# Windowed attention: scores and masked maxima issued six heads ahead of the turning, with three row buffers borrowed from a weight buffer

## The edit

Scores and maxima are issued six heads ahead instead of three, and there are six buffers for masked rows and maxima. Three of the six row buffers are new places in the buffer that later holds the first expert's down weights, so the load of these weights moves from tile 18 to behind the last exponential, and only the last third of that buffer is cleared at the start. The scores still have three banks (`SR`), and ScalarE still takes the exponential of head s+2 in step s.

```diff
     SR = 3
+    AHEAD = 6
...
-            pool.memset(env.raw_d0[:, :, :], 0.0).then_inc(raw_cleared, 1)
+            pool.memset(env.raw_d0[:, MC - 1, :], 0.0).then_inc(raw_cleared, 1)
...
-        sm = [sb(f"a_sm{i}", [P, W]) for i in range(SR)]
-        nmax = [sb(f"a_nmax{i}", [P, 1]) for i in range(SR)]
+        spare_rows = env.raw_d0[:, 0:MC - 1, :].rearrange("p c n -> p (c n)")
+        sm = [sb(f"a_sm{i}", [P, W]) for i in range(AHEAD - 3)] + [spare_rows[:, i * W:(i + 1) * W] for i in range(3)]
+        nmax = [sb(f"a_nmax{i}", [P, 1]) for i in range(AHEAD)]
...
-                if BT <= u < BT + 3:
+                if BT <= u < BT + 2:
...
                     first_weights(sp, u - BT)
+            sp.wait_ge(p_ready, N)
+            first_weights(sp, 2)
...
-            for s in range(SR):
+            for s in range(AHEAD):
                 score(s)
             for s in STEPS:
-                if s + SR < N:
-                    score(s + SR)
+                if s + AHEAD < N:
+                    score(s + AHEAD)
                 if s < N:
                     turn(s)
...
-                act.activation(pr[half][:, h % HH, :], sm[s % SR][:, :], ACT.Exp, bias=nmax[s % SR][:, :],
+                act.activation(pr[half][:, h % HH, :], sm[s % AHEAD][:, :], ACT.Exp, bias=nmax[s % AHEAD][:, :],
...
             def top(s):
                 u = s // NH
-                if s >= SR:
-                    dve.wait_ge(p_ready, s - SR + 1)
+                if s >= AHEAD:
+                    dve.wait_ge(p_ready, s - AHEAD + 1)
...
-                dve.tensor_tensor_reduce(out=sm[s % SR][:, :], in0=psS[s % SR][:, PERSIST:2 * KW], in1=m[:, :],
+                dve.tensor_tensor_reduce(out=sm[s % AHEAD][:, :], in0=psS[s % SR][:, PERSIST:2 * KW], in1=m[:, :],
                                          scale=-SCALE, scalar=3.0e38, op0=ALU.add, op1=ALU.min,
-                                         accum_out=nmax[s % SR][:, :]).then_inc(s_used, 1)
+                                         accum_out=nmax[s % AHEAD][:, :]).then_inc(s_used, 1)
...
-            for s in range(SR):
+            for s in range(AHEAD):
                 top(s)
             for s in STEPS:
-                if s + SR < N:
-                    top(s + SR)
+                if s + AHEAD < N:
+                    top(s + AHEAD)
```

## The program it belongs to

```python
def _L0_attn_ref(x, Wq, Wkv, Wk, Wv, Wo):          # x: (2, 2048, 512), normalised
    q = (x @ Wq).reshape(B, S, H, hd)               # H = 16, hd = 32
    kv_latent = x @ Wkv
    k = (kv_latent @ Wk).reshape(B, S, H, hd)
    v = (kv_latent @ Wv).reshape(B, S, H, hd)
    mask = (ki <= qi) & ((qi - ki < WINDOW) | (ki < PERSIST))     # 128, 16
    scores = jnp.einsum('bqhd,bkhd->bhqk', q, k) * scale
    scores = jnp.where(mask[None, None], scores, jnp.finfo(scores.dtype).min)
    attn = jax.nn.softmax(scores, axis=-1)
    out = jnp.einsum('bhqk,bkhd->bqhd', attn, v).reshape(B, S, D)
    return out @ Wo
...
x = x + attention(xn) * silu(experts(xn) + shared(xn))   # layer 0; layer 1 follows
```

## Baseline

| | before |
|---|---|
| median of three runs | 4188.76 us |
| the profiled execution's own time | 4193.14 us |
| its span | 4191.3 us |
| TensorE busy | 3972.2 us (95%) |
| VectorE busy | 2134.6 us (51%) |
| ScalarE busy | 1684.8 us (40%) |
| GpSimd busy | 1391.0 us (33%) |
| mean granted TensorE clock | 0.982 |

### Its profile

How to read it: one execution, slowest core, us unless ns; L and a number is a source line. 1 busy time by engine, 2 the same in 40 slices (tenths; PEclk the granted TensorE clock), 3 DMA queues, 4 the chain that set the end, 5 groups by cost and what they waited for, 6 DMA issues and landing times. The chain is left out here.

```text
span 4191.3 us, 67961 instructions
## 1 busy us (share of the span) xinstructions
PE 3972.2 (95%) x22477; PEld 3429.3 (82%) x22478; DVE 2134.6 (51%) x4217; ACT 1684.8 (40%) x3268; POOL 1391.0 (33%) x2045
## 2 busy tenths in 40 slices
PE   8969989799999999999997999998999999999998
PEld 6757777699999999989985888886788888788887
DVE  7768888444444444544535656654333334333333
ACT  3357777333344444434432433433322222222222
POOL 0044444455555555555551344443000000000000
PEclk9989999899999999999998999999999999999999
DMA  9988866455555565655644545443233133132221
GB/s 337 341 198 194 183 139 121 117 118 119 119 129 125 125 132 124 133 115 119 152 86 152 196 152 182 151 159 115 94 106 103 58 106 113 48 106 72 89 85 43
DMA packets 352045, 561.48 MB, mean 134 GB/s; under 512 B 33217, under 2 KB 198753, under 8 KB 347618
## 3 DMA queue, kind: packets, MB, share of 16 engines
q1 hardware_dynamic: 282898, 394.19, 31.4%
q0 software_dynamic: 68944, 164.62, 18.4%
HBM read 384.36 MB, written 174.34 MB: 133 GB/s over the span
## 5 line engine op out<-in xcount | busy, mean ns | idle before, releaser
L2476 POOL DMA_DIRECT2D out<-d_res x32 | 17.4, 543 | 1253.8 <-DVE d_res L2712 1253.8
L1311 POOL DMA_INDIRECT acc_d<-e_yw,e_to x208 | 336.0, 1615 | 289.2 <-ACT e_yw L1468 271.8
L2658 DVE TENSOR_TENSOR d_h<-d_sg,d_psU 128x512 f32<-128x512 f32 x136 | 93.5, 688 | 508.5 <-PE d_psU L108 449.8
L1530 DVE TENSOR_TENSOR e_h<-e_sg,e_psU 128x352 f32<-128x352 f32 x208 | 108.4, 521 | 397.7 <-ACT e_sg L1481 385.7
L994 ACT ACTIVATE a_pr<-a_sm,a_nmax 128x272 f32<-128x272 f32 x512 | 264.8, 519 | 103.4 <-DVE a_nmax L1095 66.3
L106 PE MATMUL e_psG<-e_gu,e_xT 128*128 128x352 f32 x832 | 289.5, 348 | 11.3 <-DVE e_xT L1522 10.0
L107 PE MATMUL e_psG<-e_gu,e_xT 128*128 128x352 f32 x832 | 272.5, 328 | 0.0
L108 PE MATMUL e_psG<-e_gu,e_xT 128*128 128x352 f32 x832 | 271.7, 327 | 0.0
L106 PE MATMUL e_psU<-e_gu,e_xT 128*128 128x352 f32 x832 | 270.6, 325 | 0.0
L107 PE MATMUL e_psU<-e_gu,e_xT 128*128 128x352 f32 x832 | 269.5, 324 | 0.0
L108 PE MATMUL e_psU<-e_gu,e_xT 128*128 128x352 f32 x832 | 266.3, 320 | 0.0
(11 more groups left out here) (466 smaller groups left out, 11722.6 us busy)
## 6 DMA issues: line engine op xcount, KB each, us to landing
b_gu_raw<-in_wgu SPq DMA_DIRECT2D x116, 512.0 KB, 3.7
d_gu_raw<-in_wgu SPq DMA_DIRECT2D x68, 512.0 KB, 3.2
a_q<-qk_d SPq DMA_DIRECT2D x96, 256.0 KB
a_k<-qk_d SPq DMA_DIRECT2D x96, 256.0 KB
e_rawgu<-in_w_gate SPq DMA_DIRECT2D x32, 704.0 KB
e_rawgu<-in_w_up SPq DMA_DIRECT2D x32, 704.0 KB
xT_d<-f_xT SPq DMA_DIRECT2D x16, 1024.0 KB, 9.1
qk_d<-f_q SPq DMA_DIRECT2D x16, 1024.0 KB, 6.7
```

The lines of the kernel that those rows point to most:

```text
L1311: pool.indirect_dma_start(env.acc_d, bass.IndirectOffsetOnAxis(ap=to[:, :].bitcast(U32), axis=0), yw[:, :], None, compute_op=ALU.add).then ...
L1530: dve.tensor_tensor(hv[:, :], sg[:, :], psU[:, 0:M], ALU.mult).then_inc(h_ready, 1)
L2658: ins = dve.tensor_tensor(hv[q % 2][:, :], sg[q % 2][:, :], psU[:, :], ALU.mult)
```

## Timing with the edit

New time over old: 0.9977, so close to no change.

The change makes the kernel a little faster: 4179.18 us (median of 13 runs, 4175.37 to 4181.17) against 4189.55 us of before on the same chip (13 runs, 4183.73 to 4193.85). The ratio is 0.9977, with a 95% interval of 0.9970 to 0.9984, so about 10 us. The profiled execution took 4179.48 us, with a span of 4177.7 us.

What follows compares the result with a forecast made beforehand. TensorE was taken as nearest to a bound in attention. Of its waits for exponentials about 25 us were recoverable, a third returning as other waits, with no cost from the down weights: 17 us less, 4172 us, range 4150 to 4189.

Steps and rivals of the forecast that it cites:

- A gain of over 0.2%: Whole kernel: faster by over 0.2% was given 0.72, within 0.2% 0.20, slower 0.08.
- The tile's bound: Attention stage: TensorE nearest to a bound, busy about 36 of every 40 us, VectorE and ScalarE about 32.
- its 4 us of idle time: TensorE in attention: idle 4 us in 40, about 48 us over the stage; the change can only give back from these.
- The term that was mis-sized: TensorE's waits for exponentials, 16 us by matmuls to 35 us by weight loads over the stage: about 25 us recoverable.
- let a third of it come back as other waits: Of about 25 us recoverable in attention, a third was expected to return as other waits, leaving 17 us less.
- a score still needs one of three banks: Attention scores: the score of head s+6 still needs one of three banks; coupling that stays, with no size given.
- VectorE's waits for scores: VectorE in attention: 37.7 us of waits for scores in 400 us were to keep their place in its order.
- The down weights: Their load starts at about 740 us, first reader ran at 763.82 us; those 23 us should cover it, no cost.
- The way to a slower kernel: Late keys for earlier scores: load has 2.8 us less; 1 us wait on each of 29 tiles gives about 4200 us.

## Afterwards

### Why the prediction was right, and which term was too large

The forecast was 4172 us, 17 us less than before, within 4150 to 4189; measured were 4179.18 us, about 10 us less (ratio 0.9977, 0.9970 to 0.9984). Direction and mechanism held; the size was put too high. A gain of over 0.2% had been given a chance of 0.72, and 0.23% (0.16 to 0.30) is barely that.

**The main cause.** The kernel became faster because VectorE takes the masked maxima further ahead, so that ScalarE no longer waits for them. Between 340 and 720 us these waits were 65.1 us in the kernel of before with only the weight load moved (there all are named; the trace of before names 36.2 us of them), and after the change there are none. Exponentials then reach TensorE in time in two of the three places a tile where turnings waited for them: their weight loads waited 75 times before, in that same run, and 26 times after. A tile takes 14.77 us instead of 15.09. That this is the lead and nothing else in the change is shown by two runs: with the six row buffers and the late weight load, but issue three heads ahead, the time was that of before (ratio 1.0003, 0.9994 to 1.0012); with four heads ahead instead of six the whole gain was there (0.9973, 0.9962 to 0.9983).

**The tile's bound.** The prediction took TensorE as the nearest to a bound, busy 36 of every 40 us, and said that the change could only give back from its 4 us of idle time. The gain stayed within that budget, but most of it did not come from there. These are the same 29 tiles (length, busy us of TensorE's matmuls, its weight loads, VectorE, ScalarE, GpSimd, clock, DMA share, GB/s) in the kernel of before with only the weight load moved, in the kernel after, and in the kernel after with the exponentials four heads ahead, the output projection two steps later and four score banks instead of three:

```profile
288.47:726.16 437.69, 396.53 (x4150) 341.63 (x4149) 360.06 (x1306) 348.38 (x1103) 217.16 (x352) 1.00 0.76 160
291.00:719.31 428.31, 388.62 (x4149) 344.29 (x4148) 359.91 (x1307) 325.85 (x1102) 216.81 (x353) 1.00 0.78 164
293.85:698.88 405.03, 389.87 (x4154) 343.77 (x4151) 347.04 (x1307) 331.51 (x1103) 218.03 (x352) 1.00 0.85 173
```

The matmuls' idle time is 41.2, 39.7 and 15.2 us. So of the 9.4 us that the change took off these tiles 7.9 us came as shorter busy time of the same matmuls and 1.5 us as less idle time; only the kernel with four score banks took the idle time away. Busy time can shrink without less work because a matmul's record can cover a wait of the next weight load. In the kernel of before with only the load moved:

```profile
499.68 0.51 PE L890 MATMUL a_psS<-a_k,a_q 96*128 96x288 f32 x2
...
500.32 0.42 PEld L907 LDWEIGHTS a_psP<-ident,a_pr 128*128 128x128 f32 x4 [0.37 <-ACT a_pr L996]
500.32 0.66 PE L907 MATMUL a_psP<-ident,a_pr 128*128 128x128 f32 x4
```

The weight load of the turning stands 0.37 us for an exponential, but the records of the scores before it last until 500.19 us, so the matmuls show only 0.13 us of idle time.

**The term that was mis-sized.** The prediction took 25 us of TensorE's waits for exponentials over the stage as recoverable and let a third of it come back as other waits, 17 us net. What the waits of the weight loads show, in the 380 us from 340 to 720 us, is this: before, by the run that moved only the weight load and kept time and order, 62.1 us behind exponentials and 4.0 us behind maxima of a score bank; after, by the rows below, 37.8 and 13.7 us.

```profile
PEld a_psP L909 <- ACT a_pr L998: 21.5, 26, 0.8
PEld a_psS L892 <- ACT a_pr L998: 16.3, 26, 0.8
PEld a_psS L892 <- DVE a_nmax L1099: 13.7, 25, 0.6
```

With 25.2 tiles in this stretch before and 25.7 after, 1.00 us a tile went and 0.37 us came back as waits for a bank, 0.62 us net. Over 32 tiles that is 20 us, near the 17 forecast, but a tile became only 0.32 us shorter, 10 us over 32. So the share that came back was about right, and the price was wrong: the prediction counted each microsecond that a weight load waits as one of the kernel's, and about half of it was. By the matmuls' own waits nothing would have been won: 15.8 + 10.7 + 6.2 us before, in that same run, 16.0 + 10.6 + 8.4 us after. That the net wait came out near 17 is partly luck: the 25 us were chosen between 13.4 us by matmuls and 29.1 us by weight loads in 400 us (16 and 35 over the stage), which is what the trace of before names in front of the turning. All waits for exponentials, as named in the run that moved only the load, were over twice as long, 32.7 and 62.1 us in 380 us.

**What kept the rest.** The prediction said that a score still needs one of three banks, and gave it no price. Once exponentials and projection were out of the way, this was the limit. A score three heads past the last maximum has no bank, so six heads of issue are three heads of scores ahead of VectorE, as before. VectorE's waits for scores, which the prediction let stay, grew: between 340 and 720 us from 43.8 us in the run that moved only the load to 54.8 us. When VectorE has a row of longer work, TensorE stands. In the kernel after (VectorE's and TensorE's timeline):

```profile
512.49 0.39 DVE L1139 TENSOR_TENSOR a_hits<-b_gu_raw,eid 128x192 f32<-128x192 f32 x1
...
512.81 0.68 DVE L1133 COPY a_y<-a_psXY 128x512 f32<-128x512 f32 x1
...
513.41 0.42 DVE L1099 CUSTOM_DVE_ANT_0 e_rawd<-a_psS,a_mask 128x272 f32<-128x272 f32 x1
513.77 0.08 DVE L1099 DVE_READ_ACCUMULATOR2_ANT a_nmax<- 128x1 f32 x1
...
513.90 0.40 PE L892 MATMUL a_psS<-a_k,a_q 96*128 96x288 f32 x1 [0.31 <-DVE a_nmax L1099]
```

A routing step and a copy of the output, 1 us together, come ahead of the maximum, and the score goes out 0.05 us after the maximum is read. Another score of each tile waits for an exponential (16.3 us by weight loads in the rows above), but its bank was free hardly earlier:

```profile
505.72 0.19 ACT L998 ACTIVATION_READ_ACCUMULATOR a_pr<-a_sm,a_nmax 128x1 f32 x1
505.75 0.08 DVE L1099 DVE_READ_ACCUMULATOR2_ANT a_nmax<- 128x1 f32 x1
505.96 0.19 PEld L892 LDWEIGHTS a_psS<-a_k,a_q 96*128 96x128 f32 x1 [0.62 <-ACT a_pr L998]
```

The exponential is done at 505.91 us and the maximum that frees the bank at 505.83 us, so an earlier exponential could give this score less than 0.1 us. My first account of the rest was another, that ScalarE, only two heads ahead of its own copies, loses the time while it waits for TensorE's sums. It fell: with the exponentials issued four heads ahead instead of two the time stayed (ratio 0.9978, 0.9969 to 0.9987), and the turning's wait moved to the output projection; with the projection two steps later as well it moved on to the scores (0.9969, 0.9957 to 0.9980; matmuls waited 36.4 us in front of scores between 340 and 720 us). Only a fourth score bank on top of both, taken from the turning, removed it: ratio 0.9923 (0.9909 to 0.9936), some 19 us less than without it, waits in front of scores 4.2 us. The fourth bank was not run beside the change alone, where the turning still waits 16.0 us for exponentials, so how much of the 19 us needs the other two edits stays open.

The Trainium skill (Perfetto Trace Analysis, Optimization Strategy) says that the same gap coming back over a stretch, on the engine that ought to be full, can mean too little SBUF or PSUM for the next tile. The trace of the kernel after agrees, with each of TensorE's main waits coming 25 or 26 times in 25.7 tiles, and the runs tell which of the two: twice the row buffers in SBUF, with the order of before, brought nothing, one more PSUM bank for scores about 19 us.

**The down weights.** The prediction gave their later load no cost, from 23 us between the last exponential and the weights' first reader. That held: the kernel of before with only this load moved gave a ratio of 0.9999 (0.9990 to 1.0008).

**The way to a slower kernel.** The prediction named keys that arrive late for the earlier scores as a way to lose time. That did not happen: TensorE's list of waits after the change has no row for a transfer between 340 and 720 us, although the transfer engines were busy at 0.95 from 340 to 380 us.

### What to carry to other kernels

A lead in the issue order is, at each hand-over, only as long as the places there allow: count them (here three score banks, then the row buffers) before pricing a longer lead. Waits of weight loads tell where time can be won, but here only half of what went from them was time of the kernel, and the matmuls' idle time showed almost none of it. When a wait removed comes back at another instruction of the same engine with the same count, one per tile, look for the shared resource behind all of them, and test it by giving it one more place, if need be taken from a neighbour that hardly waits for its own. A wait's label names the event that came last, which need not be the one that was needed; the program's order and a run that leaves out the named event tell them apart.

### What the runs showed that I had not expected

Two turning banks were enough: in the kernel with four score banks and two turning banks, waits of the turning for copied banks were 0.2 us in 380 us, with a pair of heads turned every 1.75 us (13.97 us for eight pairs) and copies of 0.58 to 0.69 us. And one head more of lead, not three, was enough to take ScalarE's waits for maxima from 65 us to 7 us.
